# Ten attention units of the first head group moved ahead of the feed-forward steps of a one-core transformer layer

**Profiler page.** The page is one execution under the profiler, slowest core; times in us unless marked ns, Lnnn a source line. Parts: engine busy times, 40 slices in busy tenths (PEclk is TensorE's granted clock), DMA queues, the critical chain, the costliest instruction groups (busy, mean ns, idle before and its releaser), DMA issues.

```text
span 642.8 us, 10662 instructions
## 1 busy us (share of the span) xinstructions
PE 600.0 (93%) x3763; PEld 277.8 (43%) x3763; DVE 474.5 (74%) x1194; ACT 354.1 (55%) x471; POOL 140.8 (22%) x204
## 2 busy tenths in 40 slices
PE   3939969999999989999999999999999999989996
PEld 2712125788888853333343333233423233322443
DVE  7589957776666417888887888888788878865673
ACT  2420052334344457667666666667666766765762
POOL 5337797000000000161443000100000007210110
PEclk9765557999999999999999999999999999997998
DMA  8459610111111132211122101011000002002010
GB/s 244 140 184 319 200 49 13 34 43 42 38 40 40 38 101 91 67 43 59 48 88 65 39 2 41 33 42 50 17 5 17 3 0 74 1 7 52 6 45 17
DMA packets 38333, 39.22 MB, mean 61 GB/s; under 512 B 4314, under 2 KB 31130, under 8 KB 38090
## 3 DMA queue, kind: packets, MB, share of 16 engines
q1 hardware_dynamic: 29498, 27.78, 14.3%
q10 hardware_dynamic: 6736, 6.56, 3.4%
q0 software_dynamic: 2048, 4.20, 2.5%
HBM read 23.58 MB, written 14.84 MB: 60 GB/s over the span
## 4 chain that ended last, share of the span: by engine, by line
PE 80%; DVE 10%; POOL 4%; issue 3%; ACT 2%; DMA 1%; DVEq 0%; SPq 0%
PE psO L808 19%; PE psM L751 18%; PE psS L779 17%; PE psO L1197 6%; POOL slot_x L1038 4%; PE psS L1152 4%; PE psS L1154 3%; PE psS L1153 3%; PE psM L1184 3%; DVE junk L666 2%; PE psS L760 2%; DVE rest L1368 2%; DVE mpart L663 1%; PE psM L706 1%; DVE W L1384 1%
## 5 line engine op out<-in xcount | busy, mean ns | idle before, releaser
L585 ACT ACTIVATE probs<-psS 128x1024 f32<-128x1024 f32 (+1 forms) x288 | 265.7, 975 | 124.2 <-PE psS L779 78.0
L663 DVE TENSOR_REDUCE mpart<-psM 128x1 f32<-128x512 f32 x384 | 243.8, 684 | 33.6 <-PE psM L751 31.5
L751 PE MATMUL psM<-K,Q 72*128 72x512 bf16 (+3 forms) x640 | 212.0, 378 | 16.3 <-DVE mpart L666 8.0
L779 PE MATMUL psS<-Q,K 75*128 75x512 bf16 (+3 forms) x640 | 169.9, 351 | 2.3 <-ACT probs L585 1.3
L808 PE MATMUL psO<-probs,VA 128*16 128x512 f32 (+3 forms) x1280 | 140.8, 521 | 0.3 <-ACT probs L585 0.3
L666 DVE CUSTOM_DVE_ANT_0 junk<-psM,causal 128x128 bf16<-128x128 f32 (+3 forms) x256 | 112.4, 487 | 32.5 <-PE psM L751 31.8
L751 PEld LDWEIGHTS psM<-K,Q 72*128 72x128 bf16 x640 | 55.3, 98 | 168.3 <-DVE mpart L663 80.6
L779 PEld LDWEIGHTS psS<-Q,K 75*128 75x128 bf16 x640 | 59.9, 98 | 62.4 <-ACT probs L585 14.6
L475 POOL CAST msplit<-mfull 128x16 bf16<-128x16 f32 x16 | 3.1, 196 | 260.3 <-DVE mfull L672 260.3
L1238 ACT ACTIVATE probs<-psS 128x512 f32<-128x512 f32 x39 | 23.3, 598 | 63.0 <-PE psS L1154 63.0
L808 PEld LDWEIGHTS psO<-probs,VA 128*16 128x16 f32 x1280 | 24.1, 95 | 52.1 <-issue 46.2
(11 more groups left out here) (162 smaller groups left out, 540.7 us busy)
## 6 DMA issues: line engine op xcount, KB each, us to landing
K<-kparts SPq DMA_DIRECT2D x16, 288.0 KB
Q<-qparts SPq DMA_DIRECT2D x16, 288.0 KB
attn_raw<-xnT SPq DMA_DIRECT2D x12, 256.0 KB, 2.4
slot_x<-zeros SPq DMA_DIRECT2D x1, 2496.0 KB, 12.2
ff_xg<-slot_x SPq DMA_DIRECT2D x39, 64.0 KB, 1.9
slot_y<-ff_y SPq DMA_DIRECT2D x39, 64.0 KB, 1.5
W<-w1T ACTq DMA_DIRECT2D x1, 2048.0 KB, 17.3
W<-w3T ACTq DMA_DIRECT2D x1, 2048.0 KB, 12.3
```

The costliest lines, as they stand in the source:

```text
L585: nc.scalar.activation(probs[:, q % 2, 2 * p:2 * p + heads, :], psS[:, 2 * p:2 * p + heads, :], ACT.Exp, scale=SCALE).then_inc(s_exp, 1)
L663: nc.vector.tensor_reduce(out=mpart[:, h, i, c:c + 1], in_=bank, axis=AX.X, op=ALU.max).then_inc(m_red, 1)
L751: nc.tensor.matmul(bank[:, 0:w], Q[b][0:SK, i // TC, h, i % TC * P:(i % TC + 1) * P], K[b][0:SK, c, h, 0:w], start=True, stop=True).then_i ...
L779: last = nc.tensor.matmul(bank[:, at + off:at + off + w], K[b][0:SKM, k // TC, h, k % TC * P:(k % TC + 1) * P], Q[b][0:SKM, c, h, first:CW ...
```

**Old kernel.**

- time, median of 3 runs: 641.85 us (641.63 to 643.32)
- profiled execution: 644.67 us, its span 642.8 us
- TensorE (PE) busy: 600.0 us, 93%
- VectorE (DVE) busy: 474.5 us, 74%
- ScalarE (ACT) busy: 354.1 us, 55%
- GpSimd (POOL) busy: 140.8 us, 22%
- mean granted TensorE clock: 0.929

**Computes.**

```python
xn = layernorm(x)                                    # [1, 2048, 128]
q, k, v = einsum('bsm,qhkm->qbhsk', xn, w_qkv)       # 16 heads, d_k = 8
scores = where(causal, q @ k.T / sqrt(8), -inf)
s = einsum('bsd,md->bsm', concat_heads(softmax(scores) @ v), w_o)
logits = xn @ gate_w.T                               # 8 experts, top 2 with weights wte
out = 0
for e in range(8):
    h = silu(xn @ w1[e].T) * (xn @ w3[e].T)          # F = 512
    out = out + wte[:, e:e+1] * (h @ w2[e].T)
return x + s * silu(out)
```

**Patch.** Ten units of group 0 (the three of chunk 0 and the seven of chunk 1) leave the attention stage and run in the front, between the first 84 maxima items: 33 items, three units with nine items each, five items, seven units with the other 19. The remaining 79 items of group 0 go evenly into 36 feed-forward steps instead of 12 between the second and third step and then two a step. ScalarE issues the load of W3 behind the first m rows and that of W2 behind the second, as one transfer on a semaphore of its own; its splits of W1 and W3 stand between the exponentials of the seven units. GpSimd places the values of group 0 ahead of the scatters. The maxima items of groups 1 to 3 begin at the fifth of the remaining units, the gathers at the eleventh.

```diff
-FFN_BEFORE = 12
-EARLY_ITEMS = last_block(0, NC - 2) + 1
+FFN_BEFORE = 0
+EARLY_ITEMS = 84
 FFN_ITEMS = last_block(0, NC - 1) + 1
-PER_STEP = 2
+IN_STEPS = 36
 def step_items(step):
-    n = EARLY_ITEMS + PER_STEP * (step - 2)
-    return min(n, FFN_ITEMS), min(n + PER_STEP, FFN_ITEMS)
+    spread = FFN_ITEMS - EARLY_ITEMS
+    return tuple(min(EARLY_ITEMS + spread * max(k, 0) // IN_STEPS, FFN_ITEMS) for k in (step - 2, step - 1))
...
-FIRST_UNIT = 4
-GATHER_FROM = 12
+FRONT_ITEMS = EARLY_ITEMS
+FRONT = UNIT_AT[(2, 0)]
+SECOND = UNIT_AT[(1, 0)]
+FIRST_UNIT = FRONT + 4
+GATHER_FROM = FRONT + 10
+SECOND_FROM = 65
+def front_items(q):
+    if q < SECOND:
+        return 33 + 9 * q, 42 + 9 * q
+    each = FRONT_ITEMS - SECOND_FROM
+    return tuple(SECOND_FROM + each * k // (FRONT - SECOND) for k in (q - SECOND, q - SECOND + 1))
 def unit_shares():
     cost = [sum(w for _, _, w, _ in key_blocks(*u)) + 60 for u in UNITS] * NG
+    cost[:FRONT] = [0] * FRONT
...
+THIRD_TURN = next(s for s in range(2, MT) if turn_at(0, 2) in range(*step_items(s))) + 2
...
             ffn.sp_first(sp, slot_x, route)
+            sp.wait_ge(o_row, 2)
+            store_o(0, 0)
+            def third_maxima():
+                turned(0, 2)
+                sp.wait_ge(o_row, 3)
+                store_o(0, 1)
...
+            pool.wait_ge(v_set, 1)
+            for p in range(NC):
+                pool.wait_ge(v_ok, p + 1)
+                place_v(0, p)
             route.pool_slots(pool)
...
                 if s == NC - 2:
                     ffn.pool_split(pool)
-                    pool.wait_ge(v_set, 1)
-                    for p in range(NC):
-                        pool.wait_ge(v_ok, p + 1)
-                        place_v(0, p)
                 cut_maxima(0, s)
...
-            act.wait_ge(m_mm, 20)
-            act.dma_start(W3[:, :].rearrange("p (e f) -> p e f", e=E), w3T.rearrange("e p f -> p e f")).then_inc(ew_in, 16)
-            act.wait_ge(m_mm, 40)
-            for p in range(NC):
-                act.wait_ge(parts_out[p], PARTS_IN)
-            for e in range(E):
-                act.dma_start(W2[:, e * FC * D:(e + 1) * FC * D].rearrange("p (c d) -> p c d", c=FC),
-                              w2T[e].rearrange("(c p) d -> p c d", p=P)).then_inc(ew_in, 16)
...
-            act.wait_ge(ew_in, 16 * (2 + E))
-            ffn.act_split(act)
+            for n, (g, c, j) in enumerate(ALL_UNITS[:FRONT]):
+                if n == 0:
+                    act.wait_ge(m_in[0][0], 16)
+                    act.dma_start(W3[:, :].rearrange("p (e f) -> p e f", e=E), w3T.rearrange("e p f -> p e f")
+                                  ).then_inc(ew_in, 16)
+                    for p in range(NC):
+                        act.wait_ge(parts_out[p], PARTS_IN)
+                if n == SECOND:
+                    act.wait_ge(m_in[0][1], 16)
+                    act.dma_start(W2[:, :].rearrange("p (k d) -> p k d", d=D),
+                                  w2T.rearrange("e (c p) d -> p (e c) d", p=P)).then_inc(w2_in, 16)
+                    act.wait_ge(ew_in, 16 * 2)
+                exps(n, g, c, j)
+                if n >= SECOND:
+                    ffn.act_split(act, n - SECOND)
+            ffn.act_split(act, E - 1)
+            evacuate(0, 1)
             for t in range(ffn.STEPS):
                 ffn.act(act, t, psS, psM, psO)
             for n, (g, c, j) in enumerate(ALL_UNITS):
-                exps(n, g, c, j)
+                if n >= FRONT:
+                    exps(n, g, c, j)
...
+            def unit(g, q, n0, n1, last=False):
+                cuts = [n0 + (n1 - n0) * k // 3 for k in range(4)]
+                scores(g, q, 0)
+                for n in range(cuts[0], cuts[1]):
+                    max_item(n)
+                scores(g, q, 1)
+                for n in range(cuts[1], cuts[2]):
+                    max_item(n)
+                if q and (g, q) not in ((0, FRONT), (0, SECOND)):
+                    weigh(g, q - 1, last and q > UNIT_AT[(NC - 1, 0)])
+                elif g:
+                    weigh(g - 1, NU - 1)
+                for n in range(cuts[2], cuts[3]):
+                    max_item(n)
+            def front(begin, end):
+                for q in range(begin, end):
+                    unit(0, q, *front_items(q))
+                weigh(0, end - 1)
             def attention(g, last=False):
-                for q in range(NU):
+                for q in range(FRONT if g == 0 else 0, NU):
...
-            for n in range(EARLY_ITEMS - FFN_BEFORE):
+            for n in range(front_items(0)[0]):
                 max_item(n)
             pe.wait_ge(route.slots_ok, 3)
+            front(0, SECOND)
+            for n in range(front_items(SECOND - 1)[1], SECOND_FROM):
+                max_item(n)
+            front(SECOND, FRONT)
             for t in range(ffn.EARLY):
                 ffn.pe(pe, t, ident, psS, psM, psO, max_item)
             for n in range(EARLY_ITEMS - FFN_BEFORE, EARLY_ITEMS):
                 max_item(n)
-            pe.wait_ge(ew_in, 16 * (2 + E))
+            pe.wait_ge(w2_in, 16)
+            pe.wait_ge(ew_in, 32)
...
         if self.live(s, 0):
             pe.wait_ge(self.x_in[s % 3], s // 3 * 16 + 16)
+            if s == 0:
+                pe.wait_ge(self.o_row, 3)
```

More of the change, by code:

```diff
@@ L272, in build @@
         ew_in = sem("ew_in")
+        w2_in = sem("w2_in")
         cst = sem("cst")
@@ L315, in build @@
         fin.m_red = ffn.m_red = m_red
+        ffn.o_row = o_row
         def group(g):
@@ L397, in second_stacks @@
                 set_rows(1)
-            ffn.sp(sp, slot_x, slot_y, lambda: turned(0, 2), second_stacks)
+            ffn.sp(sp, slot_x, slot_y, third_maxima, second_stacks)
             for n, (g, c, j) in enumerate(ALL_UNITS):
@@ L406, in _ @@
                     before = (g, c - 1) if c else (g - 1, NC - 1)
-                    if before[0] < NG - 1:
+                    if n > FRONT + 1 and before[0] < NG - 1:
                         sp.wait_ge(o_row, NC * before[0] + before[1] + 2)
@@ L586, in exps @@
                                          ACT.Exp, scale=SCALE).then_inc(s_exp, 1)
-                if j == 0 and n:
+                if j == 0 and n and n != FRONT:
                     evacuate(*((g, c - 1) if c else (g - 1, NC - 1)))
-            act.wait_ge(ew_in, 16 * (2 + E))
-            ffn.act_split(act)
+            for n, (g, c, j) in enumerate(ALL_UNITS[:FRONT]):
[15 more added lines that the diff above has]
+            evacuate(0, 1)
             for t in range(ffn.STEPS):
@@ L811, in weigh @@
                 last.then_inc(o_mm, 1)
+            def unit(g, q, n0, n1, last=False):
[16 more added lines that the diff above has]
+                weigh(0, end - 1)
             def attention(g, last=False):
-                for q in range(NU):
-                    n0, n1 = SHARE[g * NU + q]
-                    cuts = [n0 + (n1 - n0) * k // 3 for k in range(4)]
+                for q in range(FRONT if g == 0 else 0, NU):
                     if last:
@@ L821, in attention @@
                             fin.project(pe, k, psM, psS)
[L822 to L833, removed]
+                    unit(g, q, *SHARE[g * NU + q], last)
                 if last:
@@ L1089, in __init__, with act_split @@
         self.y_ok = sem("ff_y_ok")
[L1091 to L1096, removed]
+    def act_split(self, act, e):
+        for w in range(2):
+            cols = slice(e * F, (e + 1) * F)
+            self.nc.scalar.activation(self.high[w][:, cols], self.weights[w][:, cols], ACT.Copy
+                                      ).then_inc(self.w_high, 1)
     def pool_split(self, pool):
@@ L1129, in sp @@
         for s in range(self.STEPS):
-            if s == self.EARLY + TURN_LAG:
+            if s == THIRD_TURN:
                 third_maxima()
```

**Forecast.** TensorE was taken as the bound from the third feed-forward step on, through steps and attention. Front 16 plus steps 3 minus attention 21 gave -2 us; with a lean to a faster clock, 638.5 us, range 627 to 651.

**Effect.** Run time stayed within half a per cent, up by 0.49%.

| | before | changed |
|---|---|---|
| time, median of 20 runs | 643.36 us (639.51 to 644.99) | 646.63 us (640.28 to 650.48) |
| span of the profiled execution | 642.8 us | 638.5 us |
| mean granted TensorE clock in it | 0.929 | 0.955 |

The ratio of the changed kernel to the one before is 1.0049, 95% interval 1.0026 to 1.0071: half a per cent slower, where 0.5% faster was forecast. One thing must be known to read the profile: it is of the shortest of the 20 executions, 640.28 us, so a second one was taken (first experiment).

A forecast was written before the change was run, and what follows sets the result against it.

The forecast's parts named there:

- The steps, 3 us longer: In the feed-forward steps: fourteen more maxima items there were said to cost 3 us.
- The lean to a faster clock: For the whole kernel: a somewhat faster TensorE clock, added to the -2 us sum to forecast 638.5 us.
- The front, 16 us later: Ahead of the steps: ten units put there make the third step begin at 121 us against 105.65 us.
- price for full clock: In the front: with TensorE at full clock, the first feed-forward step comes at 106 us.
- 128 us for half clock: In the front: at half clock a unit needs 5 us of TensorE alone; the first step comes at 128 us.
- the guess for the clock: In the front: gapless work brings full clock back within some 10 us; first step taken at 115 us.
- The saving, 21 us: In the attention: ten units lasting 25.3 us leave, moved maxima items cost 4 us there, so 21 us saved.
- The strongest way to the other side: In the front: VectorE's pace keeps half clock through ten units, steps start at 128 us, time 652 us; slower given 0.28.

The follow-up runs named there:

- first experiment: The changed kernel run again with no edit, for a second profile: median 646.95 us against 642.74 us before, ratio 1.0071.

**Why the prediction was wrong.**

The forecast was 638.5 us, made of a front that is 16 us later, feed-forward steps that are 3 us longer, 21 us saved in the attention, and a lean to a faster clock. Measured: 646.63 us, 0.5% slower than before.

**Main cause.** What ten units save in the attention, 20 us, is less than what they and the items around them cost ahead of it: 15.5 us in the front and 7.4 us in the steps, where the prediction had 3 for the steps. Most of these 7.4 us, and about 5 us of the front, are no need of the change. With the load of W1 behind the first m rows the same change took 637.3 us, with no more than two items a step 639.0 us, with both 632.0 us, ratio 0.982 (0.976 to 0.988) to the kernel before.

- *The steps, 3 us longer, were the term that was mis-sized: 7.4 us* (125.7 to 133.2 us from the first to the last copy of h; the first comes as the third step begins). The prediction priced 14 more maxima items in the steps at the 0.22 us that each takes on TensorE. Seventy-nine items in 36 steps give most steps two and every fifth three. A step with two lasted some 3.4 us; one with three lasted 3.9 to 4.5 us, and the next up to 3.8. With 40 steps, two items at most, the steps took 126.4 us: the same items for 0.7 us in all, less than TensorE's price. In a step with three the third product waited 0.62 us for VectorE's reduction of the first item, as only two banks take items there, and VectorE's own chain of the step grew by one reduction.
- *The lean to a faster clock was the step that failed in kind.* From one stretch of the kernel before, in its last units (clock 0.50 from 580 to 584 us, 0.71 to 588 us, 1.00 behind), the prediction took that gapless work brings the clock back within some 10 us. With products added so that TensorE had no gap, it stayed at half past 116 us, and the kernel, which then had these products to do too, took 666 us. Two profiles of the same changed kernel, 638.5 and 644.1 us long, differ by 5.5 us, all of it ahead of the steps, where the seven units ran at half clock to 92 us in one and to 101 us in the other. The mean granted clock was higher than before all the same (median 0.942 of 20 executions, against 0.932 of seven of the kernel before), but it gave no gain beyond the parts, which add up to a loss.
- *The front, 16 us later, came out in its sum by luck.* In a typical execution the first copy of h came 15.5 us later (120.7 against 105.25 us). The prediction had the first unit begin at 62 us, when 33 items were done, and put the wait for the first m rows at nothing. The items were done by 62 us, but TensorE waited 5.1 to 6.4 us, with VectorE and ScalarE idle too, for a 12 KB store that took 7.5 to 8.7 us while the load of W1 filled the DMA engines. With that load moved the store took 2 us, and the first unit began 5.8 us sooner and without a wait. The Trainium skill, in "DMA: Bandwidth & Descriptors", section "Issuing engines are not separate DMA queues", says that transfers started by different engines end up on the same 16 DMA engines and interleave. The trace agrees, with a store on one engine's queue 5.5 us slower for a load on another's. The prediction's own price for full clock, 106 us for the first step, is 4 us more than its terms (62, 19 and seven times 3 make 102), and its 115 us lie between that and 128 us for half clock without a working; 121 us less 105.65 us is 15.4 us, not 16. The first step came at 115.5 us in the typical execution: the guess for the clock covered the wait.
- *The saving, 21 us, was right.* From the last copy of h in the steps to the evacuation of chunk 1 in the last group the kernel before took 330.8 us and the changed one 310.8 us in both of its profiles. Up to the evacuation of chunk 3 in the first group 25.4 us are gone, the length of the ten units; 5.5 us come back in the later groups, whose units take up the moved maxima items.
- *The strongest way to the other side, half clock through the ten units and 652 us,* came half true: the clock fell while VectorE set the pace, but came back before the units were over.

The slow store could be read in the kernel before, where nothing waited for it. There the store of the first m rows began at 55.6 us, and their load back, which follows its landing, only at 64.9 us (the first starts in these two rows):

```profile
L348 SPq DMA_DIRECT2D mparts<-mturn x16: 698/720/1212, 55.6 to 579.2; - x16
L339 SPq DMA_DIRECT2D Q<-mparts x16: 238/254/268, 64.9 to 585.7; - x16
```

In the sum of a typical execution: 15.5 + 7.4 - 20.0 = +2.9 us up to the last group, beside +3.3 us between the medians of 20 runs. The whole of the two profiles differs by 1.3 us, as the tail is 1.6 us shorter (81.05 and 79.43 us). In the profiles of the other kernels it took 81.7 to 83.2 us, with TensorE at half clock for a shorter or longer part of it, so this difference is not put to the change.

**What to carry to other kernels.**

When work is moved into a stage that seems to have room, look up what the moved work must wait for there, and how long that took where nothing waited for it: here a 12 KB round trip through memory that nothing waited for before became the head of the chain, and a 2 MB load that was not urgent made its store four times as long. Work spread evenly over the steps of a pipeline should be counted in whole items per step: here seven steps got a third item, one more than there were banks, and cost 6.7 us that 40 steps with two at most did not. A profile of one execution should be set beside the spread of the times before a gain is read from it.

**What the runs showed of the hardware.**

In the kernel with doubled products TensorE stayed at 1.2 GHz through 16 of 16 us, three windows in a row (60 to 108 us), although it had no gap. Most of this work was products of 72 and 75 rows; weighted-value products at 89, 99 and 104 us did not bring the clock up either, and it rose at about 118 us, behind eight more of them. In the changed kernel TensorE went to 2.4 GHz at 76 us (first profile) and 77.6 us (second), each time behind eight weighted-value products, fell again while TensorE waited on VectorE's reductions (5.68 of 7 us busy from 78 to 85 us in the first), and came back at 92 us in one execution and about 101 us in the other. What decides between them is not settled by these runs.
